# Attention, reaction and experts in one kernel: values weighed before the next transposes, each pair's routing one step earlier, a new order behind the last scores

## The edit

The weighing of values moves ahead of the transposes of the next probabilities within a step, and the transposes are split into two halves. The transposed inverses of the row sums go to the second half of the transposes' bank instead of the pair's bank. Projection, token scores, ranking and places of each pair move one step earlier in all engines' lists. The choice of the first tiles moves into the last step. Behind the last scores, TensorE's fillers (keep_busy with the late bank) go, pair 2's steps and the first tiles' turns are placed further ahead in the list, the banks of the expert tiles are swapped, and the lists of VectorE, ScalarE and GpSimd follow.

```diff
         def uv_bank(t):
-            return ps_s[t % 2][:, 0:512]
+            return ps_s[(t + 1) % 2][:, 0:512]
...
         def inv_bank(u):
-            return (ps_u[:, 256:512], ps_u[:, 256:512], ps_u[:, 256:512], x_bank[:, 0:T], x_bank[:, T:2 * T])[u]
+            return ps_s[1][:, 768:896] if u == 4 else ps_t[:, 512:512 + T * UNIT[u][1]]
+        def inverse_step(u):
+            return (5, 9, 13, 15)[u]
         def invT_copied(u):
-            return u + 1
+            return (1, 3, 5, 6, 8)[u]
...
-            return (2, 3, 6, 7)[p]
+            return (2, 4, 7, 9)[p]
...
-            return n % 2 == 0 and n >= 6 or n == STEPS - 1
+            return n % 2 == 0 and n >= 6
...
             split_w12(1)
+            channel_terms(0)
             add_output_bias(1)
-            channel_terms(0)
             repeat_du(0)
+            carry_gates(0)
             split_w12(2)
-            carry_gates(0)
             split_w12(3)
...
-            def copy_duT_invT(p):
-                act.wait_ge(duT_mm, p + 1)
-                act.wait_ge(invT_mm, p + 2)
-                act.wait_ge(yT_cp, p + 1)
-                nc.scalar.activation(turned_sb[:, :, :], ps_u[:, :].rearrange("d (b s) -> d b s", b=4), ACT.Copy)\
-                    .then_inc(pair_cp, 1)
...
                     copy_q(1)
-                if n == 5:
-                    copy_invT(0)
                 if n == 6:
                     copy_v(1)
+                if n % 4 == 0 and n >= 8:
+                    copy_duT((n - 8) // 4)
                 if n % 4 == 1 and n >= 9:
-                    copy_duT_invT((n - 9) // 4)
-                if n % 4 == 2 and n >= 10:
-                    tanh_gap((n - 10) // 4)
+                    tanh_gap((n - 9) // 4)
+                if n % 4 == 1 and n >= 5:
+                    copy_invT((n - 5) // 4)
+                if n == STEPS - 1:
+                    copy_invT(3)
                 exps(n, 0, QC)
-                if n % 4 == 3:
+                if n % 4 == 3 and n < STEPS - 1:
                     spread_inverses((n - 3) // 2)
+                if n == STEPS - 2:
+                    spread_inverses(B - 2)
                 if n % 4 == 0 and n >= 4:
...
                 exps(n, QC, 2 * QC)
-            copy_invT(3)
             copy_probsT_half(STEPS - 2, 1)
+            copy_probsT_half(STEPS - 1, 0)
             spread_inverses(B - 1)
-            copy_probsT_half(STEPS - 1, 0)
-            copy_probsT_half(STEPS - 1, 1)
+            copy_duT(2)
             first_residual(3)
...
             repeat_du(2)
-            copy_duT(2)
+            round_x(0)
             first_residual(4)
+            tanh_gap(2)
+            round_x(1)
             repeat_du(3)
-            tanh_gap(2)
-            round_x(0)
-            round_x(1)
             copy_duT(3)
...
             for m in range(STEPS):
-                if m % 4 == 3 and m >= 7:
-                    norm_y((m - 7) // 4)
+                if m % 4 == 0 and m >= 8:
+                    diffuse_along((m - 8) // 4)
+                    diffuse((m - 8) // 4)
+                if m % 4 == 1 and m >= 9:
+                    rank_experts((m - 9) // 4)
+                if m == STEPS - 2:
+                    rate_tiles()
                 if m == STEPS - 1:
-                    rate_tiles()
-                if m % 4 == 2 and m >= 10:
-                    rank_experts((m - 10) // 4)
+                    choose_tiles()
+                    tabulate_first()
                 row_max(m, 0)
-                if m % 4 == 2 and m >= 10:
-                    find_places((m - 10) // 4)
+                if m % 4 == 2 and m >= 6:
+                    norm_y((m - 6) // 4)
                 row_max(m, 1)
...
                     late_keys()
-                if m % 4 == 3 and m >= 7:
-                    first_residual((m - 7) // 4)
+                if m % 4 == 1 and m >= 9:
+                    find_places((m - 9) // 4)
+                if m % 4 == 2:
+                    invert_sums((m - 2) // 2)
                 if m % 4 == 0 and m >= 4:
                     invert_sums((m - 4) // 2 + 1)
-                if m % 4 == 0 and m >= 8:
-                    diffuse_along((m - 8) // 4)
-                    diffuse((m - 8) // 4)
                 if m >= 2:
                     copy_probsT_half(m - 2, 0)
-                    if not second_half_by_act(m - 2):
-                        copy_probsT_half(m - 2, 1)
-                if m % 4 == 2:
-                    invert_sums((m - 2) // 2)
+                if m % 4 == 2 and m >= 6:
+                    first_residual((m - 6) // 4)
+                if m >= 2 and not second_half_by_act(m - 2):
+                    copy_probsT_half(m - 2, 1)
+            diffuse_along(2)
             copy_probsT_half(STEPS - 2, 0)
+            diffuse(2)
+            norm_y(3)
             invert_sums(B - 1)
-            choose_tiles()
-            norm_y(3)
-            tabulate_first()
-            diffuse_along(2)
-            diffuse(2)
+            count_first()
+            copy_probsT_half(STEPS - 1, 1)
+            what_first_leave()
             norm_y(4)
-            count_first()
+            rest_of_x(0)
+            rank_experts(2)
             diffuse_along(3)
             diffuse(3)
-            what_first_leave()
-            rank_experts(2)
-            rest_of_x(0)
+            find_places(2)
             diffuse_along(4)
             diffuse(4)
-            find_places(2)
             rest_of_x(1)
...
             gate_hidden(0)
+            rank_experts(3)
             rest_of_x(2)
...
                     rest_of_x(SECOND)
-                if t == 1:
-                    rank_experts(3)
                 silu(t)
...
-                    pe.wait_ge(pair_cp, invT_copied(0))
+                    pe.wait_ge(k_low, 2)
                 for b in range(HALF):
...
-            def transpose_probs(n):
+            def transpose_probs_half(n, i):
                 pe.wait_ge(exp_done, n + 1)
...
                     pe.wait_ge(k_high, 1)
-                for i in range(2):
-                    if n:
-                        pe.wait_ge(pT_cp[i], n)
-                    for c in range(QC * i, QC * i + QC):
-                        last = nc.tensor.transpose(ps_t[:, T * c:T * c + T], probs[:, n % 3, c, :], ident[:, :])
-                    last.then_inc(pT_done, 1)
+                else:
+                    pe.wait_ge(pT_cp[i], n)
+                for u in range(4):
+                    if i == 1 and n == inverse_step(u) - 2:
+                        pe.wait_ge(pair_cp, invT_copied(u))
+                for c in range(QC * i, QC * i + QC):
+                    last = nc.tensor.transpose(ps_t[:, T * c:T * c + T], probs[:, n % 3, c, :], ident[:, :])
+                last.then_inc(pT_done, 1)
...
-                    pe.wait_ge(pair_cp, invT_copied(3))
+                    pe.wait_ge(exp_done, STEPS)
+                else:
+                    pe.wait_ge(pT_cp[1], inverse_step(u) - 2)
                 for i, b in enumerate(range(batches(u).start, batches(u).stop)):
...
                 if g == 0:
-                    pe.wait_ge(pair_cp, invT_copied(4))
+                    pe.wait_ge(exp_done, STEPS - 1)
                 elif g == 1:
...
                     pe.wait_ge(lo_done, 4)
+                    pe.wait_ge(exp_done, STEPS)
+                if t == 1:
                     pe.wait_ge(du_done, 4)
-                if t == 1:
-                    pe.wait_ge(exp_done, STEPS)
                 if t >= 2:
...
                 if t == 0:
-                    pe.wait_ge(exp_done, STEPS)
+                    pe.wait_ge(pair_cp, invT_copied(4))
+                if t == 1:
                     pe.wait_ge(pT_cp[0], STEPS)
-                    pe.wait_ge(pT_cp[1], STEPS)
                 if t >= 2:
...
-            late_bank = ps_s[1][:, 768:1024]
...
                     pe.wait_ge(bias_done, 1)
-                if m == 6:
-                    project_v(1)
-                if m == 7:
-                    pe.wait_ge(v_cp, 2)
-                if m % 4 == 3 and m >= 7:
-                    if m > 7:
-                        pe.wait_ge(place_mul, (m - 7) // 4)
-                    project_out((m - 7) // 4)
-                if m % 4 == 1 and m >= 9:
-                    transpose_du((m - 9) // 4)
-                if m % 4 == 2 and m >= 10:
-                    if m == 10:
-                        pe.wait_ge(c_route, 13)
-                        pe.wait_ge(c_route_f, 1)
-                    positions((m - 10) // 4)
-                if m == 5:
-                    pe.wait_ge(k_low, 2)
-                if m % 4 == 1 and m >= 5:
-                    transpose_inverses((m - 5) // 4)
-                if m >= 2:
-                    transpose_probs(m - 2)
+                for u in range(4):
+                    if m == inverse_step(u):
+                        transpose_inverses(u)
                 if m >= 3:
                     weigh_values(m - 3)
+                if m % 4 == 0 and m >= 8:
```

(54 more changed lines are left out.)

## The computation

```python
h = einsum("bsd,bdh->bsh", x, W[cat]) + b[cat]           # per-batch weights
q, k, v = heads(h @ Wq.T + bq), heads(h @ Wk.T + bk), heads(h @ Wv.T + bv)
scores = einsum("bhir,bhjr->bhij", q @ Wq_lsr, k @ Wk_lsr) / sqrt(32)
y = softmax(causal(scores)) @ v
x = x + y @ Wo.T + bo
du = zX * lap_x(x) + zY * lap_y(x) + zR * x * (1 - x)    # reflecting edges
top_vals, top_idx = top_k(du @ Wg, 2)
weights = softmax(top_vals)
out = x + sum over e of weights[e] * ((silu(du @ W1[e]) * (du @ W2[e])) @ W3[e])
```

## Baseline

| what | before |
|---|---|
| median of 3 runs | 140.63 us (140.61 to 141.5) |
| the profiled execution's own time | 139.33 us |
| its span in the profile | 137.6 us |
| TensorE busy | 120.5 us, 88% of the span |
| VectorE busy | 96.5 us, 70% |
| ScalarE busy | 91.2 us, 66% |
| GpSimd busy | 94.4 us, 69% |
| mean granted TensorE clock | 0.974 |
| chain that ended last | TensorE 44%, issue 14%, GpSimd 11%, SyncE's queue 9%, VectorE 9%, DMA 7% |

### Its profile

How to read it: one execution, slowest core, us unless ns; L and a number is a source line. 1 busy time by engine, 2 the same in 40 slices (tenths; PEclk the granted TensorE clock), 3 DMA queues, 4 the chain that set the end, 5 groups by cost and what they waited for, 6 DMA issues and landing times.

```text
span 137.6 us, 3592 instructions
## 1 busy us (share of the span) xinstructions
PE 120.5 (88%) x1035; PEld 84.2 (61%) x1035; DVE 96.5 (70%) x269; ACT 91.2 (66%) x383; POOL 94.4 (69%) x167
## 2 busy tenths in 40 slices
PE   5999999999999979999999999898799999995000
PEld 5978634446665646565687875676488877873000
DVE  4957568977886998699889869678366756782022
ACT  0240899999997988799997535655377766764000
POOL 6989895999942888873686638677757655567300
PEclk9999999999999999999999999999999999999955
DMA  2659999199989000011010224113644311511042
GB/s 69 164 165 260 243 221 286 50 363 472 279 272 345 25 0 5 0 39 43 22 58 5 46 56 116 39 63 86 166 98 120 90 39 40 161 44 38 0 152 79
DMA packets 13357, 16.57 MB, mean 120 GB/s; under 512 B 2196, under 2 KB 12056, under 8 KB 13241
## 3 DMA queue, kind: packets, MB, share of 16 engines
q1 hardware_dynamic: 10009, 13.27, 33.0%
q0 software_dynamic: 1632, 2.24, 6.6%
q10 hardware_dynamic: 1696, 0.82, 2.1%
HBM read 13.31 MB, written 9.59 MB: 166 GB/s over the span
## 4 chain that ended last, share of the span: by engine, by line
PE 44%; issue 14%; POOL 11%; SPq 9%; DVE 9%; DMA 7%; ACT 3%; POOLq 0%; DVEq 0%
POOL y_lines L664 10%; PE ps_s L1333 10%; PE ps_t L1346 8%; SPq L461 5%; PE ps_m L1364 5%; PE ps_u L1513 4%; SPq L465 4%; PE ps_s L1329 3%; DMA x_tiles<-sorted_du 3%; DMA w_nat<-y_lines 2%; ACT probs L772 2%; DVE probsT L913 2%; DMA y_lines<-xT,x_tiles 2%; PE ps_u L1381 1%; PE ps_u L1401 1%
## 5 line engine op out<-in xcount | busy, mean ns | idle before, releaser
L772 ACT ACTIVATE probs<-ps_s,neg_max 128x128 f32<-128x128 f32 x128 | 45.8, 422 | 3.9 <-DVE neg_max L905 3.9
L772 ACT ACTIVATION_READ_ACCUMULATOR probs<-ps_s,neg_max 128x1 f32 x128 | 32.6, 262 | 0.0
L664 POOL DMA_INDIRECT y_lines<-w_nat,x_tiles x24 | 23.8, 992 | 12.0 <-issue 8.3
L905 DVE TENSOR_REDUCE neg_max<-ps_s 128x4 f32<-128x512 f32 x32 | 20.7, 685 | 8.5 <-PE ps_s L1333 8.5
L657 POOL DMA_INDIRECT sorted_du<-pay,place_i x16 | 15.8, 987 | 7.5 <-issue 3.8
L1507 PE MATMUL ps_t<-w_sb,hiddenT 128*128 (+1 forms) x100 | 17.0, 292 | 2.0 <-ACT hiddenT L825 1.8
L1507 PEld LDWEIGHTS ps_t<-w_sb,hiddenT 128*128 128x128 f32 x100 | 13.4, 190 | 8.6 <-issue 6.5
L1333 PE MATMUL ps_s<-k_slot,qT 32*128 32x512 f32 x64 | 18.0, 640 | 0.0
L1346 PE MATMUL ps_t<-ident,probs 128*128 128x128 f32 x128 | 16.9, 275 | 0.0
L913 DVE COPY probsT<-ps_t 128x512 f32<-128x512 f32 x25 | 16.1, 678 | 0.6 <-PE ps_t L1346 0.6
L1346 PEld LDWEIGHTS ps_t<-ident,probs 128*128 128x128 f32 x128 | 14.2, 141 | 3.7 <-issue 2.0
(11 more groups left out here) (270 smaller groups left out, 251.0 us busy)
## 6 DMA issues: line engine op xcount, KB each, us to landing
sorted_du<-blank_rows SPq DMA_DIRECT2D x1, 5850.0 KB, 23.3
w_nat<-in_L_ffn_W_dram SPq DMA_DIRECT2D x2, 1024.0 KB, 9.0
x_tiles<-sorted_du SPq DMA_DIRECT2D x25, 65.0 KB, 2.0
w_nat<-y_lines SPq DMA_DIRECT2D x3, 256.0 KB, 2.9
x_nat<-in_x_dram SPq DMA_DIRECT2D x2, 256.0 KB, 3.5
cond_w_sb<-in_L_cond_W_dram SPq DMA_DIRECT2D x6, 64.0 KB, 2.6
y_lines<-w_nat,x_tiles POOLq DMA_INDIRECT x24
out_dram<-x_nat SPq DMA_DIRECT2D x3, 128.0 KB, 1.8
```

What stands on the lines that cost most here:

```text
L664: pool.indirect_dma_start(out=y_lines, out_offset=bass.IndirectOffsetOnAxis(ap=x_tile(t)[:, D:D + 1].bitcast(I32), axis=0), in_=y_tile(t), ...
L772: last = nc.scalar.activation(probs[:, n % 3, i, :], ps_s[z][:, T * i:T * i + T], ACT.Exp, bias=neg_max[:, z, i:i + 1], accum_out=row_sum[ ...
L905: nc.vector.tensor_reduce(neg_max[:, n % 2, QC * i:QC * i + QC], s_bank(n, i).rearrange("i (c j) -> i c j", c=QC), AX, ALU.max, negate=True)\
```

## Expected

TensorE's queue was taken to bound the attention loop, and GpSimd's scatters, then tile returns, the end. Scatters, fetch, turn and returns moving 3.0 us sooner took 140.6 us to 137.6 us, between 135.6 and 140.6.

## Measured

The kernel now needs 4.5% more time.

The changed kernel took 147.84 us (median of 4 runs, 146.76 to 150.71) beside 141.06 us of the kernel before (140.61 to 141.66): a ratio of 1.0453, with a 95% interval of 1.0365 to 1.0540. It is 4.5% slower. The ratios and intervals in this document compare executions in the chip's fast state only, so they differ a little from the quotients of the medians.

The account below looks back on a forecast made before the run.

Parts of the forecast that it names:

- the first pair's routing stops holding TensorE up: Attention loop before 50 us: of about 2.4 us TensorE stands for pair 0's positions matmul, some 1.5 us go.
- the scatters of pair 2 (batches 4 and 5) begin about one step sooner: GpSimd behind the loop: pair 2's scatters move from 80.98 us to near 77.5 us, a step being about 3.6 us.
- pair 3's 3.0 us sooner: Same GpSimd queue: pair 3's scatters move from 87.02 to near 84 us; fetch, turn and returns move with them.
- waits at unready positions or gates: TensorE and ScalarE stand at both pairs: two new 1.2 us waits give 143.0 us; slower by over 1% had chance 0.14.

## Review

### Why the prediction was wrong

The prediction was 137.6 us, 3.0 us less than before. The measured change is 4.5% more. The main cause is one swap in GpSimd's list that the prediction did not look at: carry_gates(0), which has to wait for the first pair's gates, was put in front of the two weight splits (8.5 us of work that waits for nothing). GpSimd idled 4.1 us for the gates and then had the splits in front of the second pair's channel terms, which began at 56.15 us although their input stood at 52.4 us. TensorE's queue runs in order and had that pair's transpose next, so it stood 2.8 us, and its granted clock then was 0.57 on the mean of the 16 us from 60 to 76 us (1.00 in the kernel before). The last scores came 8.1 us later than before, and the end 8.2 us.

With that swap undone alone, the last scores came 8.0 us sooner and the ratio fell from 1.045 (1.06 when measured again) to 1.023. With the swap left in and the gap filled by useless transposes, the last scores came 6.0 us sooner: at that point the larger part of the loss is the clock, and not the wait that lowers it. By the end 4.3 us of these 6.0 were left (a span of 141.5 us against 145.8), and the ratio was 1.036 (1.026 to 1.046). Put into the kernel before, the swap alone made the same standing, 2.86 us, and cost 2.6% by the two lower of its four runs (3.7% by the median of all four).

On the clock the rows read 0.50 and 1.00, with values between for stretches that hold some of both; a group of four score matmuls took 2.08 us at 0.50 and 1.13 us at 1.00. The Trainium skill, "TensorE: Matmul & The Clock Gate", section "What's actually happening", says that a gate passes half or all of the array's clock pulses, 1.2 or 2.4 GHz, by how busy the engine has lately been; the traces agree, with the two levels and with a fall behind each of three standings (2.8 us in the changed kernel, 2.9 us in the kernel before with the swap alone, 2.9 us with the order undone and the tables behind the loop), while the gap filled with transposes had none. Shorter standings went either way: behind one of 1.96 us (GpSimd's order undone and ten fillers behind the loop) the clock fell to 0.50, and behind one of 1.98 us at the same transposes (the gap filled) it stayed at 1.00.

Point by point:

- That the first pair's routing stops holding TensorE up, worth 1.5 of 2.4 us: this term was too large. The 2.4 us were read from the waits of weight loads (PEld), and while these wait, the matmuls before them can still run. The matmuls themselves stood 0.79 us in the kernel before, at the first pair alone:

```profile
50.03 0.29 PEld L1424 LDWEIGHTS ps_u<-base_f,ones_f 1*128 1x128 f32 x2 [1.59 <-issue]
...
50.06 0.37 PE L1424 MATMUL ps_u<-base_f,ones_f 1*128 1x32 f32 x2 [0.79 <-DVE chosen_b L994]
```

  In the changed kernel they did not stand there, and the loop was 1.05 us ahead at step 12. That this lead came from the earlier routing is not shown. With GpSimd's order undone it was 0.3 us. With the swap alone put into the kernel before, and the routing where it was, the 0.79 us were gone too and step 12 came 1.1 us sooner (55.41 against 56.51 us): GpSimd was idle then, VectorE's gap took 0.16 us instead of 0.72, and chosen_b, for which the positions wait, was there at 48.81 instead of 49.91 us. With GpSimd's order undone the last scores, at 67.37 us, were as late as the 67.22 us of before.
- That the scatters of pair 2 (batches 4 and 5) begin about one step sooner, and pair 3's 3.0 us sooner: this step failed, and the whole forecast gain hung on it. With GpSimd's order undone they began at 81.02 and 87.80 us, against 80.98 and 87.02 us before. Most of the lead was lost before GpSimd. Pair 2's residual was 2.2 us ahead (67.35 against 69.60 us), the transpose of its du 1.4 us (74.58 against 76.02), and its expert scores only 0.2 us (76.73 against 76.90), because TensorE's new list weighs the last two steps' values between these two calls. Its places were 0.6 us ahead (79.89 against 80.53). GpSimd's list then took the rest: there the channel terms of the last batch stand in front of pair 2's gates and scatters, in the new list as in the old one. In that run they ran from 78.39 to 79.89 us and the gates until 80.20 us, though the places were there at 80.08 us. The prediction moved the scatters with the start of the pair's routing and did not follow the calls between, on TensorE and on GpSimd.
- That only waits at unready positions or gates could make it slower, with 143.0 us: right in kind (unready gates began it, though on GpSimd), but too small. One standing of TensorE of 2.8 us came, at the second pair, and I had priced standings by their length. Of the 8.0 us at the last scores, 6.0 us were the clock behind it.
- The rest, about 2% with GpSimd's order undone. The traces of two such runs show the tables of the first tiles in front of the last step's row maxima, 1.8 and 3.1 us of VectorE; TensorE stood 0.7 and 2.0 us behind them, and in the second case the clock read 0.60 from 72 to 76 us. With the tables and the first tile's turn late as well the ratio was 1.010 (0.999 to 1.021). That is consistent with the tables as the rest, but the intervals overlap. Fillers behind the loop did not help (1.027). What remains open is how much of this 2% is the tables and how much the other new lists; pair 3's places, for one, came at 87.52 us with the swap undone and at 86.16 us before.

### What to carry to other kernels

When calls change places in several engines' lists, follow each engine's list for itself, and ask of every call that waits what stands behind it: long work that waits for nothing belongs in front of a short call that waits. A call is as early as the last engine of its path puts it. Read a standing of TensorE from its matmuls and not from its weight loads: here 2.4 us of the one were 0.79 us of the other. And price a standing of some 3 us by the rows behind it as well as by its length, since here, up to the last scores, the clock behind it cost 6 us where the standing cost 2.

### What the runs showed of the hardware that was not expected

One VectorE instruction on 8 elements, the one that writes row_tab, took 0.155 us in the kernel before, 0.58 us with GpSimd's order undone, and 1.18 us in the run with the ten fillers behind the loop. It is the same instruction; what differs in the rows is what GpSimd does at the time. VectorE's instruction in the last of these, and GpSimd's timeline beside it:

```profile
69.36 1.18 DVE L1037 SCALAR_TENSOR_TENSOR row_tab<-best_f,far 1x8 int32<-1x8 f32 x1
```

```profile
69.28 0.60 POOL L638 TENSOR_TENSOR side_sum<-x 128x256 f32<-128x256 f32 x1
69.85 0.68 POOL L640 TENSOR_TENSOR react_x<-react,x 128x256 f32<-128x256 f32 x1
```

VectorE's instruction stretched from 69.36 to 70.54 us, and GpSimd's second one ended at 70.53 us. In the run with GpSimd's order undone alone VectorE's ended at 69.56 us, and GpSimd's react (L634) at 69.55 us. When GpSimd was idle, with the tables behind the loop, it took 0.155 us again. The Trainium skill, "SBUF — State Buffer", section "SBUF: two separate sides", says that VectorE and GpSimd share one pair of ports as an exclusive lock, and that a VectorE operation with two inputs in SBUF waits for a GpSimd operation that reads SBUF and has started first; these ends agree with it. The two one-input instructions ahead of it, which write expert_tab and far, stretched as well in that run, to 0.54 and 0.60 us from 0.15 and 0.16 us in the kernel before. The three together took 1.2 us more in it than with the order undone alone, which is the difference between the tables' 3.1 us in the one and 1.8 us in the other.
